# One load moved in the queue, the last batch's second-layer attention formed turned, and new orders of work on four engines

## The diff under test

The load of the last batch's x is issued behind those of the four heads' weights. In units 3 and 4 `turn_p` no longer transposes the attention matrix: it multiplies it by a diagonal matrix of the reciprocal row sums, which VectorE makes (`diag`), so that the turned matrix comes out normalised. `head_out` then forms the result with its features on the partitions, and `turn_out` and `out_high` fall away for these units; b2 comes in by a product of its own (`add_bias`), and `out_plus_b2` falls away too. Two filler calls `warm_up(2, 4)` are gone. PSUM banks and the orders of the calls are new on all engines but SyncE's stores; some calls change engine (`adjacency_full(0)`, `hidden(1)`, `hidden(2)`, `w2_high` stays on ScalarE but later, several `normalise` and `ht_high`).

```diff
             load(1)
             load(2)
-            load(3)
             load_head(0)
             load_head(1)
             load_head(2)
             load_head(3)
+            load(3)
...
+        TURNED_UNITS = range(BATCHES - 1, BATCHES - 1 + NT)
+        def diagonal_made(u):
+            return TURNED_UNITS[0] + 2 * (u - TURNED_UNITS[0] + 1)
...
             def turn_p(h, u):
                 pe.wait_ge(p_ready[h] if h == LAST else pn_ready[h], u + 1)
+                if h == LAST and u in TURNED_UNITS:
+                    pe.wait_ge(rinv_ready[h], diagonal_made(u))
+                    _, ts, _, n = unit(u)
+                    for j in range(NT):
+                        last = nc.tensor.matmul(tiles(BANK_PT[h][u])[:, j, n], p[h][:, ts[0], j * P:(j + 1) * P], diag[:, ts[0], :],
+                                                start=(j == 0), stop=(j == NT - 1))
+                    last.then_inc(pt_psum[h], 1)
+                    return
...
             def head_out(h, u):
+                if h == LAST and u in TURNED_UNITS:
+                    i = ts[0]
+                    outs = [(tiles(BANK_PV[h][u])[:, i, c * P:(c + 1) * P], c == 0,
+                             [(w2h_w[:, j, c * P:(c + 1) * P], pt_w[:, j, i * P:(i + 1) * P]) for j in range(NT)]) for c in range(DT)]
+                    whole_products(outs).then_inc(pv_psum[h], 1)
+                    return
...
             def ffn_hidden(u):
-                pe.wait_ge(ot_hi, u + 1)
+                if u in TURNED_UNITS:
+                    pe.wait_ge(hh_ready[LAST], u + 1)
+                else:
+                    pe.wait_ge(ot_hi, u + 1)
...
+            def add_bias(u):
+                pe.wait_ge(late_in, LATE_IN)
+                nc.tensor.matmul(tiles(BANK_Y[u])[:, unit(u)[1][0], :], ones_row[:, :], b2_r[0:1, :], start=True, stop=False)
...
             def add_residual(u):
+                if u in TURNED_UNITS:
+                    i = ts[0]
+                    pe.wait_ge(hh_ready[LAST], u + 1)
+                    for c in range(DT):
+                        nc.tensor.matmul(tiles(BANK_Y[u])[:, i, c * P:(c + 1) * P], ot_w[:, c, i * P:(i + 1) * P], ident[:, :],
+                                         start=False, stop=False)
+                    return
...
             spread_a(0)
             own_products(0)
             neighbour_products(0)
+            gathered(1)
+            turn_h1(1)
+            pe.wait_ge(x1_ready, 1)
             spread_a(1)
+            pe.wait_ge(degrees, 2)
             spread_a(2)
-            pe.wait_ge(degrees, 2)
-            turn_h1(1)
-            gathered(1)
             own_products(1)
             spread_a(3)
             neighbour_products(1)
             pe.wait_ge(deg_b_ready, 2)
+            turn_h2(0)
             gathered(2)
-            turn_h2(0)
-            pe.wait_ge(x1_ready, 1)
+            pe.wait_ge(columns1_ready, 2)
+            features(2, 0)
             turn_h1(2)
-            pe.wait_ge(columns1_ready, 1)
-            warm_up(2, 4)
-            warm_up(2, 4)
-            pe.wait_ge(columns1_ready, 3)
-            features(2, 0)
...
+            add_bias(3)
+            pe.wait_ge(y_ready, 2)
             ffn_hidden(2)
-            pe.wait_ge(y_ready, 2)
+            pe.wait_ge(ex_ready[4], 3)
             turn_p(4, 3)
-            pe.wait_ge(ex_ready[4], 3)
+            pe.wait_ge(z_ready[2], 5)
+            add_bias(4)
             turn_p(4, 4)
             head_out(4, 3)
             head_out(4, 4)
             ffn_output(2)
-            pe.wait_ge(f_full, 3)
-            turn_out(3)
-            pe.wait_ge(z_ready[2], 5)
-            turn_out(4)
             ffn_hidden(3)
...
@@ VectorE @@
             def inverse(h, u):
+                if h == LAST and u in TURNED_UNITS:
+                    dve.wait_ge(constants, CONST_IDENT)
+                    nc.vector.reciprocal(rinv[h][:, b, t], rsum[h][:, b, t]).then_inc(rinv_ready[h], 1)
+                    dve.wait_ge(rinv_ready[h], diagonal_made(u) - 1)
+                    nc.vector.tensor_scalar(diag[:, ts[0], :], ident[:, :], rinv[h][:, b, ts[0], :], None, ALU.mult).then_inc(rinv_ready[h], 1)
+                    return
...
@@ the start of GpSimd's list @@
             rstd_1(1)
+            wij_low(0)
             rstd_1(2)
             x_plus_bias(1)
             rstd_1(3)
-            wij_low(0)
             rstd_2(0)
             wv_low(0)
...
@@ the start of ScalarE's list @@
+            adjacency_full(0)
             affine_1(0, 0)
             affine_1(0, 1)
             setup_degrees()
+            wij_high(0)
             aht_high(0)
             h1t_high(0)
+            wij_high(1)
```

More of the change, by code:

```diff
@@ L122, in gnn_block_kernel @@
         BANK_BIAS = 3
[L123 to L136, removed]
+        BANK_SPREAD = [4, 5, 0, 2]
+        BANK_H1T = [2, 7, 7, 5]
+        BANK_AH = [1, 6, 6, 4]
+        BANK_X1 = [5, 1, 7, 6]
+        BANK_H2T = [3, 6, 4, 5]
+        BANK_L2 = [2, 0, 2, 4]
+        BANK_OT = [6, 4, 1, 0, 0]
+        BANK_FF = [5, 6, 2, 1, 3]
+        BANK_Y = [5, 2, 7, 6, 0]
+        BANK_WH = [[2, 0, 6, 6], [0, 2, 6, 0], [4, 6, 2, 6]]
+        BANK_ROWS = [[4, 5, 5, 4], [5, 7, 0, 2], [5, 7, 6, 0]]
+        BANK_PT = [[6, 1, 4, 7, 0], [4, 4, 4, 5, 0], [5, 4, 2, 0, 0], [7, 0, 3, 1, 0], [5, 3, 1, 3, 1]]
+        BANK_PV = [[5, 1, 3, 4, 0], [4, 5, 5, 5, 0], [5, 4, 4, 6, 0], [4, 0, 2, 7, 0], [4, 4, 3, 4, 5]]
+        HEAD_ORDER = [[1, 3, 2, 0], [3, 1, 2, 0], [1, 2, 3, 0], [0, 3, 2, 1]]
         def tiles(k):
@@ L420, in _ @@
             wij_low(1)
+            x_plus_bias(2)
+            rstd_2(1)
             rstd_1(4)
-            rstd_2(1)
             h1_low(3)
-            x_plus_bias(2)
             x_plus_bias(3)
             normalise(1, 0)
+            wo_low(1)
             wo_low(0)
-            wo_low(1)
             rstd_2(2)
@@ L701, in _ @@
             pe.wait_ge(deg_b_ready, 2)
+            turn_h2(0)
             gathered(2)
-            turn_h2(0)
-            pe.wait_ge(x1_ready, 1)
+            pe.wait_ge(columns1_ready, 2)
+            features(2, 0)
             turn_h1(2)
-            pe.wait_ge(columns1_ready, 1)
-            warm_up(2, 4)
-            warm_up(2, 4)
-            pe.wait_ge(columns1_ready, 3)
-            features(2, 0)
+            pe.wait_ge(x1_ready, 2)
             features(1, 0)
+            features(0, 0)
             pe.wait_ge(h1t_lo, 1)
-            features(0, 0)
             own_products(2)
             pe.wait_ge(aht_lo, 1)
+            turn_h2(1)
+            pe.wait_ge(wh_lo[2], 1)
             rows_of(0, 0)
-            pe.wait_ge(wh_lo[2], 1)
-            turn_h2(1)
             rows_of(1, 0)
@@ L736, in _ @@
             turn_p(2, 0)
-            pe.wait_ge(x1_ready, 4)
+            pe.wait_ge(pt_lo[1], 1)
             head_out(1, 0)
-            turn_p(0, 0)
             pe.wait_ge(z_ready[1], 2)
             turn_p(3, 0)
+            pe.wait_ge(x1_ready, 4)
+            turn_p(0, 0)
             pe.wait_ge(pt_lo[2], 1)
@@ L748, in _ @@
             pe.wait_ge(hh_ready[2], 1)
+            head_out(0, 0)
+            pe.wait_ge(wh_lo[1], 2)
+            layer2(1, 0)
+            pe.wait_ge(hh_ready[3], 1)
             turn_h2(2)
-            pe.wait_ge(wh_lo[1], 2)
-            head_out(0, 0)
-            pe.wait_ge(hh_ready[3], 1)
+            layer2(3, 0)
+            pe.wait_ge(wh_lo[2], 2)
             features(0, 2)
-            pe.wait_ge(wh_lo[2], 2)
-            layer2(3, 0)
-            layer2(1, 0)
+            layer2(2, 0)
+            pe.wait_ge(hh_ready[0], 1)
             rows_of(0, 2)
-            pe.wait_ge(hh_ready[0], 1)
             turn_p(1, 1)
-            layer2(2, 0)
             pe.wait_ge(wh_lo[0], 2)
@@ L774, in _ @@
             head_out(2, 1)
+            pe.wait_ge(pt_lo[3], 2)
+            head_out(3, 1)
+            pe.wait_ge(wh_lo[0], 3)
+            features(1, 2)
+            pe.wait_ge(w2h_lo, 1)
+            features(2, 2)
             pe.wait_ge(z_ready[2], 1)
[L776 to L779, removed]
             turn_h2(3)
-            pe.wait_ge(hh_ready[0], 2)
-            features(2, 2)
             pe.wait_ge(hh_ready[3], 2)
+            layer2(3, 1)
+            pe.wait_ge(hh_ready[2], 2)
             turn_p(1, 2)
-            pe.wait_ge(hh_ready[2], 2)
-            layer2(3, 1)
             pe.wait_ge(wh_lo[1], 3)
@@ L817, in _ @@
             features(2, 3)
+            pe.wait_ge(f_full, 1)
+            ffn_output(0)
             pe.wait_ge(w2h_lo, 2)
-            ffn_output(0)
+            features(1, 3)
             pe.wait_ge(hh_ready[2], 3)
-            features(1, 3)
             head_out(4, 1)
@@ L1035, in elu_exp @@
                 if h == LAST:
-                    act.wait_ge(rinv_ready[h], u + 1)
+                    turned = u in TURNED_UNITS
+                    if not turned:
+                        act.wait_ge(rinv_ready[h], u + 1)
                     for i in ts:
```

(191 more changed lines are left out.)

29 lines of the change are left out of this document (10 added, 19 removed).

## What the kernel has to compute

```python
h = relu(layernorm(x))                       # x: [32, 256, 256]
x = x + deg * (h @ Wi.T + b) + adj @ (h @ Wj.T)
h = relu(layernorm(x))
def gat(v, W, a):                            # one head
    Wh = v @ W
    e = leaky(f1(Wh)[:, None] + f2(Wh)[None, :])
    return softmax(where(adj > 0, e, -1e9)) @ Wh
g = elu(concat(gat(h, W[k], a[k]) for k in range(4)))
o = elu(gat(g, W_out, a_out))
y = relu(o @ w1 + b1) @ w2 + b2 + o
x = x + layernorm(y) * gamma + beta
```

## Where the time went without the edit

| what | before |
|---|---|
| time, median of 3 runs (lowest, highest) | 146.38 us (146.2, 146.58) |
| time of the profiled execution | 146.05 us |
| its span, slowest core | 144.2 us |
| PE busy | 137.5 us (95%) |
| DVE busy | 123.7 us (86%) |
| ACT busy | 110.7 us (77%) |
| POOL busy | 57.1 us (40%) |
| chain that ended last: PE's share | 82% |
| chain: PE without a break | 15.50 to 126.98 us |
| reciprocal of one tile's row sums, DVE L1482 | 0.15 us |
| one `tensor_scalar` of 128x256, DVE L1500 | 0.27 to 0.29 us |
| low part of half of the heads' weights, POOL L309 | 2.36 to 2.38 us |

### Its profile

The page is one execution under the profiler, slowest core; times in us unless marked ns, Lnnn a source line. Parts: engine busy times, 40 slices in busy tenths (PEclk is TensorE's granted clock), DMA queues, the critical chain, the costliest instruction groups (busy, mean ns, idle before and its releaser), DMA issues.

```text
span 144.2 us, 3279 instructions; the slowest of 8 cores (143.6 to 144.2 us)
## 1 busy us (share of the span) xinstructions
PE 137.5 (95%) x1004; PEld 128.3 (89%) x1004; DVE 123.7 (86%) x412; ACT 110.7 (77%) x262; POOL 57.1 (40%) x58
## 2 busy tenths in 40 slices
PE   6999899999999999999999999999999999999970
PEld 2478788999999999999999999999999999987850
DVE  1557999899999999998999489899967999859973
ACT  4373898999999999969898996999987780267410
POOL 2303999507377500186704134521290060520512
PEclk9999999999999999999999999999999999999999
DMA  5799995000000000000000000000010000001122
GB/s 97 177 233 283 283 274 80 2 0 0 5 2 0 0 5 0 2 0 0 7 0 0 0 7 0 0 2 5 16 59 0 5 0 0 0 0 33 44 73 75
DMA packets 6723, 6.38 MB, mean 44 GB/s; under 512 B 817, under 2 KB 6578, under 8 KB 6706
## 3 DMA queue, kind: packets, MB, share of 16 engines
q1 hardware_dynamic: 6706, 6.17, 16.4%
HBM read 5.12 MB, written 1.05 MB: 43 GB/s over the span
## 4 chain that ended last, share of the span: by engine, by line
PE 82%; DMA 4%; ACT 3%; SPq 3%; issue 2%; DVE 2%; POOL 1%; POOLq 1%; ACTq 0%
PE bank L472 46%; PE bank L639 16%; PE bank L490 9%; PE bank L481 6%; DMA x_all<-in_x_dram 4%; PE bank L598 3%; PE bank L528 1%; SPq L254 1%; DVE st L1339 1%; ACT p_all L1006 1%; POOL rs L350 1%; ACT hs L946 1%; PE bank L497 1%; SPq L248 1%; POOLq L34 1%
## 5 line engine op out<-in xcount | busy, mean ns | idle before, releaser
L1006 ACT ACTIVATE p_all<-z_all,negm 128x256 f32<-128x256 f32 x40 | 20.0, 506 | 0.2 <-DVE negm L1466 0.2
L995 ACT ACTIVATE z_all<-z_all,f 128x256 f32<-128x256 f32 x40 | 17.9, 508 | 1.1 <-DVE m L1456 0.9
L1456 DVE CUSTOM_DVE_ANT_0 z_all<-bank,mask 128x256 f32<-128x256 f32 x40 | 14.5, 420 | 2.9 <-PE bank L598 1.9
L390 POOL TENSOR_TENSOR p_all<-p_all,rinv 128x512 f32<-128x512 f32 x7 | 7.2, 1041 | 18.4 <-DVE rinv L1482 18.4
L472 PE MATMUL bank<-pt_hi,wh_hi 128*128 128x256 f32 x64 | 13.6, 293 | 0.0
L639 PE MATMUL bank<-wo_hi,ht_hi 128*128 128x258 f32 x64 | 13.3, 289 | 0.0
L1291 DVE TENSOR_TENSOR pt_lo<-bank,pt_hi 128x512 fp32r<-128x512 f32 x17 | 11.5, 685 | 2.0 <-ACT pt_hi L1022 2.0
L1022 ACT ACTIVATE pt_hi<-bank 128x512 fp32r<-128x512 f32 x17 | 9.9, 593 | 4.1 <-PE bank L490 4.1
L639 PE MATMUL bank<-wo_lo,ht_hi 128*128 128x258 f32 x64 | 12.9, 283 | 0.0
L472 PE MATMUL bank<-pt_hi,wh_lo 128*128 128x256 f32 x64 | 12.7, 279 | 0.0
L1040 ACT ACTIVATE p_all<-bank,minus_one 128x512 f32<-128x512 f32 x16 | 10.9, 685 | 1.8 <-PE bank L472 1.7
(11 more groups left out here) (177 smaller groups left out, 409.8 us busy)
## 6 DMA issues: line engine op xcount, KB each, us to landing
z_all<-in_L_gnn_W_heads_dram SPq DMA_DIRECT2D x4, 256.0 KB, 7.9
hh_all<-in_L_gnn_W_out_dram SPq DMA_DIRECT2D x1, 1024.0 KB, 8.7
x_all<-in_x_dram SPq DMA_DIRECT2D x3, 256.0 KB, 7.6
out_dram<-x_all SPq DMA_DIRECT2D x3, 256.0 KB, 2.9
wij<-in_L_gnn_W_t_dram SPq DMA_DIRECT2D x2, 256.0 KB, 4.6
w_f<-in_L_gnn_w_dram SPq DMA_DIRECT2D x2, 256.0 KB, 6.4
x_all<-in_x_dram SPq DMA_DIRECT2D x2, 128.0 KB, 2.9
p_all<-in_adj_t_dram SPq DMA_DIRECT2D x2, 128.0 KB, 3.3
```

The costliest lines, as they stand in the source:

```text
L995: nc.scalar.activation(z[h][:, i, :], z[h][:, i, :], ACT.Prelu, bias=f1, alpha=SLOPE).then_inc(leaky_ready[h], 1)
L1006: last = nc.scalar.activation(p[h][:, i, :], z[h][:, i, :], ACT.Exp, bias=m, accum_out=rsum[h][:, b, i, :])
L1456: last = nc.vector.tensor_tensor_reduce(z[h][:, i, :], tiles(BANK_ROWS[k][b])[:, h % 2, :], mask[:, i, :], 1.0, -3e38, ALU.add, ALU.max, m ...
```

## A guess before measuring

TensorE was taken to bound the kernel, its chain unbroken from 15.5 to 127 us. Savings of 0.86 + 0.2 + 0.3, near 1.3 us, gave 145.1 us from 146.38, 8 times in 10 between 144.1 and 146.4 us.

## Timing with the edit

New time over old: 1.0082, so slower.

The changed kernel takes longer. Over seven runs of each, its median is 149.77 us (147.37 to 150.58) against 146.39 us (146.2 to 146.7); the ratio of two of its runs (147.37 and 147.86 us) to those of before is 1.0082, 95% interval [1.0054, 1.0109]. The other five are left out of the ratio because a core showed a lower granted clock in them, which is why the median stands higher than the ratio.

The account below looks back on a forecast made before the run.

Parts of the forecast that it names:

- the step that failed: Whole kernel: only TensorE work removed, or waits in the start and the tail, can move the time.
- strongest rival: Middle: ten products delayed 0.2 us each, nothing saved at the start, about 147.5 us; chance of slower 0.13.
- The filler matmuls (0.86 us): Start: two fillers cost 0.86 us of TensorE's chain, saved only if the first features start earlier too.
- the earlier weights: Start: low part of the heads' weights, finished by GpSimd at 24.69 us, expected ready about 1 us earlier.
- the start as a whole: Start: 0.86 us from the fillers plus 0.2 us from beginning batch 1 earlier.
- The 0.2 us for beginning batch 1 at once: Start: TensorE begins batch 1 at 14.33, not 15.50; later a_heads transposes cost 0.87 us, leaving perhaps 0.2.
- the middle, for which the forecast counted nothing: Middle: the sum of TensorE work stays the same, so no gain or loss counted.
- The moved load: Start: lands the heads' weights sooner, helping their low part be ready about 1 us earlier; no separate size.
- The tail, forecast as a saving of 0.3 us: Tail: 0.7 us gained before the hidden products, less diagonal and float32 product costs partly hidden; net about 0.3 us.
- what fell away ahead of the hidden products: Tail: transposes and copies delay the hidden products to 135.20 though unit 4's result is ready at 134.48; saves 0.7 us.
- The diagonal, priced at 0.4 us: Tail: reciprocal and diagonal ahead of the turned product cost some 0.4 us.
- The products with the diagonal: Tail: float32 products at 0.25 us replace transposes at about 0.11; 0.3 us more over both units, part hidden.

## Looking back

### Why the prediction was wrong

The forecast was 145.1 us, 1.3 us less than before; the change made the kernel 0.82% slower in the runs that enter the ratio, some 1.2 us.

**The main cause was no term of it.** The forecast said that only TensorE work that is removed, or waits in the start and the tail, could move the time, and counted nothing for what the new orders do to the other engines. That is the step that failed. The new orders bring two tiny VectorE instructions to where GpSimd runs long ones back to back. The nb of shift_2(0) comes up, on some cores, within 0.04 us of the moment at which GpSimd goes from one instruction to the next. Where it misses its turn it takes 1.3 us in place of 0.16, pushes the ve of statistics_1(4) into the next GpSimd instruction (1.60 us in place of 0.20), and TensorE waits 1.9 us for h2t_lo. The profiled execution shows this on two of eight cores, with 147.2 and 148.0 us where the others have 143.7 to 144.9; over seven runs 10 of 56 core spans are at 146.0 us or more (before: 143.6 to 144.2), and the slowest of eight cores is the time. With one added wait on GpSimd that lets the VectorE instruction through first, the kernel was level with the one before (ratio 0.9992, interval [0.9975, 1.0009], on a chip on which the changed kernel without the wait was not run), and in four profiled executions with this wait none of 32 cores missed; with the miss forced on all eight cores the ratio was 1.0174 on that same chip. The prediction took one core's rows as the kernel; its strongest rival, stalls opened by the new orders, had the right side, but expected ten delays of 0.2 us each in the middle with nothing saved at the start, and not one wait of 1.9 us on single cores.

**The filler matmuls (0.86 us) and the earlier weights.** The mechanism held on cores that did not miss: the weights' low part was ready 1.3 us earlier (23.40, not 24.69, on core 0) and the first features began 0.85 us earlier there and 0.79 us earlier on core 1, against 1.06 forecast for the start as a whole. The 0.2 us for beginning batch 1 at once did not come. On core 1 TensorE did begin batch 1 1.02 us earlier (14.06, not 15.08), but the transposes of a_heads took the 0.87 us that the forecast gave them, and TensorE then waited 0.50 us for the copy h1t_high of batch 1, which stood behind other work in ScalarE's new list (0.5 to 0.7 us on every core): a loss of 0.35 us in place of the gain. And 0.44 us of the earlier features was only moved: turn_h1(2), transposes that stood ahead of the first features, now follows them. At the beginning of the tail core 1 had 0.59 us left. Other cores that did not miss lost up to 1.0 us more in the middle, for which the forecast counted nothing; where was not followed further than waits of 0.2 to 0.3 us each for ScalarE and VectorE.

**The moved load.** The forecast let it land the weights sooner, as part of the start's gain. With the load alone put back (and the added wait kept) the ratio was 1.0006, interval [0.9976, 1.0035], against 0.9992: nothing measurable.

**The tail, forecast as a saving of 0.3 us.** It took 13.31 us in place of 13.01, so 0.3 us more. On core 1, before and after: the stretch with the first bias product grew by 0.65 us; the one with the turned products of both units and the second bias product by 0.77 (0.94 before, 1.71 after); what fell away ahead of the hidden products gave 0.95 back, more than the 0.7 forecast, as they start at once after ffn_output(2); the rest gave 0.17. The term left out was the bias product, one for each unit: each holds TensorE for 0.62 us (127.47 to 128.09, and 130.17 to 130.79), the second in front of the product that was already due. Without both, the tail took 12.80 us, so they cost 0.5 us and turned a saving of 0.2 us into a loss. The diagonal, priced at 0.4 us, was hidden: unit 4's was ready at 130.01, before the second bias product began. The products with the diagonal were priced at 0.3 us over both units, but by the forecast's own figures (0.25 against 0.11 us, two for each of two units) that is 0.56; the two of a unit held TensorE for 0.54 and 0.55 us, where two transposes take 0.22. The turned form as such is worth a little: with the old form in the same new order, and no bias products, the tail took 13.52 us.

Sum on core 1: 0.79 at the start, -0.20 in the middle, -0.30 in the tail, 0.29 us in all, which is why its span went from 143.9 to 143.7 us only. Even without the missed turn the forecast of 1.3 us was more than four times too large.

### What to carry to other kernels

Read every core of a run before and after, not the slowest alone: a time that is a maximum over eight cores can be decided by a near miss that a single core's profile shows as a comfortable order. Where a short VectorE instruction with both inputs in SBUF comes up close to the change between two long GpSimd instructions, make the order certain with a wait of GpSimd on VectorE; with the one tried here the ratio to the kernel before was 0.9992, against 1.0082 without it in the first measurement. And when a copy or a transpose falls away, price what carries its side work (here a bias that an addition on GpSimd used to bring) at its full time on the bounding engine.

### What the runs showed of the hardware

- A VectorE instruction that already waits when a GpSimd instruction ends is served before the next one. On nine cores of the two profiled executions of the changed kernel nb came up 0.33 or 0.34 us ahead of h_lo and took 0.39 or 0.40 us (core 1: 18.95 to 19.35, with h_lo beginning at 19.29); in the kernel before, ve took 0.70 to 0.72 us on all eight cores and nb went through behind it. On the seven other cores nb came at the hand-over itself: 0.02, 0.02 and 0.03 us ahead of h_lo it had to wait out the whole next instruction (1.31 to 1.32 us), 0.03 to 0.06 us ahead it got in (0.15 to 0.16 us). How the chip decides was not tried.
- The same wait of TensorE, 1.75 to 1.90 us on the eight cores of one execution, was followed by a fall to the lower clock level (0.50 to 0.69 granted in two stretches of 2 us) on four of them and by 1.00 throughout on the other four. The Trainium skill, "TensorE: Matmul & The Clock Gate", section "Part 1: The HAM clock gate (the "warmup" mystery)", says that the activity monitor is free-running and does not start with the kernel. That would fit some cores falling and others not; no run here shows the monitor itself.
- A float32 product with a single row of weights (K = 1, 256 columns) held TensorE for 0.62 us, until the next product began, in place of 0.43 to 0.44 us for one of 128 rows (two in 0.87 us, 136.79 to 137.66 on core 1). Around it the weight loads do not run ahead: its own load and that of the next product start with their products (127.47 and 128.09), where others there start some 0.12 us before. Why was not tried.
